# Weight rotation and feed-forward merged into one block, with the first batch's norm between the rotation's turns

**Trace summary.** How to read it: one execution, slowest core, us unless ns; L and a number is a source line. 1 busy time by engine, 2 the same in 40 slices (tenths; PEclk the granted TensorE clock), 3 DMA queues, 4 the chain that set the end, 5 groups by cost and what they waited for, 6 DMA issues and landing times. The chain is left out here.

```text
span 3270.4 us, 66365 instructions
## 1 busy us (share of the span) xinstructions
PE 2874.6 (88%) x24456; PEld 2399.4 (73%) x24456; DVE 2066.4 (63%) x3288; ACT 1362.6 (42%) x2498; POOL 1119.2 (34%) x1310
## 2 busy tenths in 40 slices
PE   0674648999999999999999999779999999999999
PEld 0673536787778777787777877538888888888888
DVE  7784669888888888889888888353322232222322
ACT  1113625555555555555555555353222232222321
POOL 3651304554455554555555555500000100000000
PEclk9999968999999999999999999889999999999999
DMA  2037723333333333333333333240000000000000
GB/s 59 0 52 195 233 57 105 108 105 96 105 104 111 104 101 102 105 113 102 104 102 102 116 102 103 78 155 14 14 14 27 14 14 14 14 27 14 14 14 14
DMA packets 132929, 247.71 MB, mean 76 GB/s; under 512 B 16000, under 2 KB 83200, under 8 KB 132352
## 3 DMA queue, kind: packets, MB, share of 16 engines
q1 hardware_dynamic: 130304, 234.78, 24.3%
q10 hardware_dynamic: 2304, 8.42, 0.7%
HBM read 195.96 MB, written 47.19 MB: 74 GB/s over the span
## 5 line engine op out<-in xcount | busy, mean ns | idle before, releaser
L985 PE MATMUL m_pi<-m_xn,w_hi 128*128 128x257 f16 x4608 | 816.7, 282 | 46.9 <-ACT m_sd L1185 28.7
L985 PE MATMUL m_pi<-m_xn,w_lo 128*128 128x257 f16 x2304 | 645.1, 280 | 0.0
L985 PEld LDWEIGHTS m_pi<-m_xn,w_hi 128*128 128x128 f16 x4608 | 443.6, 100 | 150.4 <-issue 40.5
L1303 DVE SCALAR_TENSOR_TENSOR m_acc<-m_xb,m_cw,m_acc 128x257 f32<-128x257 f32 x960 | 491.0, 578 | 98.6 <-ACT m_acc L1137 98.4
L1321 DVE TENSOR_TENSOR_SCAN m_dec<-m_dec,m_ident 128x386 f32<-128x386 f32 x512 | 459.8, 938 | 0.0
L1748 ACT ACTIVATE f_sg<-f_pg,ws_ug 128x257 f32<-128x257 f32 x256 | 122.1, 477 | 752.5 <-PE f_pg L1663 752.3
L1800 DVE SCALAR_TENSOR_TENSOR f_mid<-f_pu,ws_ug,f_sg 128x257 f32<-128x257 f32 x256 | 124.2, 485 | 461.3 <-PE f_pu L1663 461.3
L1663 PE MATMUL f_pg<-f_x,ug_hi 128*128 128x257 f16 x2048 | 358.7, 276 | 30.6 <-issue 23.7
L1663 PE MATMUL f_pu<-f_x,ug_hi 128*128 128x257 f16 x2048 | 360.0, 276 | 0.0
L1135 ACT ACTIVATE m_xb<-m_pi,m_vb,m_vm 128x257 f32<-128x257 f32 x320 | 180.3, 564 | 268.6 <-PE m_pi L985 265.5
L1663 PE MATMUL f_pu<-f_x,ug_lo 128*128 128x257 f16 x1024 | 282.2, 276 | 0.0
(11 more groups left out here) (244 smaller groups left out, 5469.7 us busy)
## 6 DMA issues: line engine op xcount, KB each, us to landing
m_dec<-scratch_a SPq DMA_DIRECT2D x128, 772.0 KB, 4.4
p_wst<-in_W_in SPq DMA_DIRECT2D x16, 576.0 KB, 5.7
m_rs<-scratch_rs SPq DMA_DIRECT2D x64, 129.0 KB, 3.4
p_hb<-scratch_h SPq DMA_DIRECT2D x16, 514.0 KB, 7.2
scratch_xn<-p_xsp ACTq DMA_DIRECT2D x16, 514.0 KB, 5.3
m_xn<-scratch_xn SPq DMA_DIRECT2D x16, 514.0 KB, 5.3
m_hb<-scratch_h SPq DMA_DIRECT2D x64, 128.5 KB, 4.8
scratch_h<-m_h SPq DMA_DIRECT2D x64, 128.5 KB, 3.9
```

Source lines behind the costliest of these rows:

```text
L985: ins = nc.tensor.matmul(dst, w(k), x(k), start=k == first and m == 0, stop=k == stop - 1 and m == 2)
L1303: STT(out=acc[:, slot, j, :], in0=xb[:, slot, j, k:k + L], scalar=cw[:, c + j, k:k + 1], in1=acc[:, slot, j, :], op0=ALU.mult, op1=ALU.add ...
```

**Old kernel.**

| what | us |
|---|---|
| time, median of 3 runs | 3272.61 |
| the profiled execution's own time | 3272.23 |
| its span in the trace | 3270.4 |
| rotation, first load issued to last low part written | 2119.04 to 2175.12 |
| first batch's load issued, landed | 2175.40, 2179.0 |
| GpSimd's sums of the tokens, 1.09 + 0.64 | 2179.10 to 2180.91 |
| mean's matmul; variance's matmul | 1.20; 1.23 |
| ScalarE before the root: table load, root | 1.28, 0.48 |
| VectorE's normalising multiply | 1.23 |
| ScalarE's high part of the input; GpSimd's low part | 1.06; 2.13 |
| gate's and up's first 12 matmuls, against 1.33 each later | 2.76, 2.05 |
| last matmul of the rotation, begun | 2169.6 |

**Task.**

```python
def _layernorm(x, axis=-1, eps=1e-05):
    m = jnp.mean(x, axis=axis, keepdims=True)
    v = jnp.var(x, axis=axis, keepdims=True)
    return (x - m) / jnp.sqrt(v + eps)

def _L0_ffn_ref(input, SU_ug, SU_dp, Wscale_ug, Wscale_dp, W_up, W_gate, W_down):
    HIDDEN, INTER, SCALE = 512, 2048, 64.0
    ...
    n = SU_ug.shape[0]
    x = input.reshape(-1, n)
    x = fwht(x * SU_ug) / SCALE
    x_up = x @ W_up.T * (Wscale_ug[:INTER] * SCALE)
    x_gate = x @ W_gate.T * (Wscale_ug[INTER:] * SCALE)
    x = jax.nn.silu(x_gate) * x_up
    x = fwht(x * SU_dp) / SCALE
    x = x @ W_down.T * (Wscale_dp * SCALE)
    return x.reshape(input.shape)
...
h = h + _L0_ffn_ref(_layernorm(h, axis=-1), ...)      # h is 16 x 257 x 512
```

**Change tried.** The rotation's instructions move into the block of `ffn_phase`, ahead of its batches. The first batch's norm is cut into steps that stand between turns (counted from 0): the mean's matmul and the centring behind turn 2, the square behind turn 3, the variance's matmul behind turn 5, the root and the normalising behind turn 6, the high part behind turn 8. The rotation uses the six banks of gate, up and down instead of eight, because the mean and the variance keep theirs. The Hadamard matrix and the first turn's weights are loaded first, then the scales; the first batch is loaded behind the second turn's weights. TensorE waits for the last low part before the first batch.

```diff
-def rotate_phase(nc, t, scratch, ffn):
-        ps = [ctx.enter_context(nc.psum_tensor(f"r_ps{i}", [P, 512], F32)) for i in range(8)]
...
 def ffn_phase(nc, t, scratch, keep, ffn, out):
...
+        rot = pu + pgt + pd
...
+        MEAN_AT, SQUARE_AT, VAR_AT, ROOT_AT, HIGH_AT = 2, 3, 5, 6, 8
+        def target(n, q, which):
+            kind, c = turns[n]
+            bank = rot[(4 * n + q) % 6]
...
         @block.sync
         def _(sp):
-            sp.dma_start(h1[:, 0, :, :], scratch["h1"][0]).then_inc(h1_in[0], 16)
+            sp.dma_start(had[:, :], t["hadamard"]).then_inc(had_in, 16)
+            for n, (kind, c) in enumerate(turns):
+                if n >= SLOTS:
+                    sp.wait_ge(rotated, 4 * (n - SLOTS + 1))
+                sp.dma_start(wst[:, n % SLOTS, :, :], scratch[kind + "_sum"][4 * c:4 * c + 4]
+                             .rearrange("c p n -> p c n")).then_inc(w_in[n % SLOTS], 16)
+                if n == 0:
+                    for dst, src in ((su, "SU_ug"), (sd_in, "SU_dp"), (ws_ug, "Wscale_ug"), (ws_dp, "Wscale_dp")):
+                        sp.dma_start(dst[:, :], t[src]).then_inc(small_in, 16)
+                if n == 1:
+                    sp.dma_start(h1[:, 0, :, :], scratch["h1"][0]).then_inc(h1_in[0], 16)
...
         @block.tensor
...
-            pe.wait_ge(consts, 1)
-            mean(0)
-            var(0)
+            pe.wait_ge(had_in, 16)
+            for n, (kind, c) in enumerate(turns):
+                s = n % SLOTS
+                pe.wait_ge(w_in[s], 16 * (n // SLOTS + 1))
+                for q in range(4):
+                    if 4 * n + q >= 6:
+                        pe.wait_ge(w_lo_done, 4 * n + q - 5)
+                    width = (UCOLS if kind == "ug" else 4 * DCOLS)
+                    nc.tensor.matmul(rot[(4 * n + q) % 6][:, :], had[:, :], wst[:, s, :, width * q:width * (q + 1)],
+                                     start=True, stop=True).then_inc(rotated, 1)
+                if n == MEAN_AT:
+                    mean(0)
+                if n == VAR_AT:
+                    var(0)
+            pe.wait_ge(w_lo_done, 4 * len(turns))
...
         @block.scalar
...
             act.wait_ge(consts, 1)
-            square(0)
-            deviation(0)
-            high(0, None)
+            act.wait_ge(scales, 4)
+            for n in range(len(turns)):
+                for q in range(4):
+                    act.wait_ge(rotated, 4 * n + q + 1)
+                    for hi, src, scale in target(n, q, "hi"):
+                        ins = A(hi, src, ACT.Identity, scale=scale)
+                    ins.then_inc(w_hi_done, 1)
+                if n == SQUARE_AT:
+                    square(0)
+                if n == ROOT_AT:
+                    deviation(0)
+                if n == HIGH_AT:
+                    high(0, None)
...
         @block.vector
...
             dve.wait_ge(consts, 1)
-            center(0, 0)
-            normalise(0)
+            TS = nc.vector.tensor_scalar
+            dve.wait_ge(small_in, 16 * 4)
...
+            dve.wait_ge(scales, 4)
+            for n in range(len(turns)):
+                for q in range(4):
+                    dve.wait_ge(w_hi_done, 4 * n + q + 1)
+                    for (lo, src, scale), (hi, _, _) in zip(target(n, q, "lo"), target(n, q, "hi")):
+                        ins = STT(out=lo, in0=src, scalar=scale, in1=hi, op0=ALU.mult, op1=ALU.subtract)
+                    ins.then_inc(w_lo_done, 1)
+                if n == MEAN_AT:
+                    center(0, 0)
+                if n == ROOT_AT:
+                    normalise(0)
...
-            rotate_phase(nc, t, scratch, ffn)
             ffn_phase(nc, t, scratch, keep, ffn, out)
```

More of the change, by code:

```diff
@@ L1597, in ffn_phase @@
         eps = sb("f_eps", [P, 1])
+        SLOTS = 4
+        NU, ND = 2 * NB // 4, NB // 4
+        had = sb("r_had", [P, P])
+        wst = sb("r_wst", [P, SLOTS, 4, PIECE])
+        su, sd_in = sb("r_su", [P, KT]), sb("r_sd", [P, IT])
         ws_ug, ws_dp = ffn["ws_ug"], ffn["ws_dp"]
@@ L1603, in ffn_phase @@
         pv = ctx.enter_context(nc.psum_tensor("f_pv", [P, 512], F32))
+        rot = pu + pgt + pd
+        small_in, scales, had_in = sem("r_small_in"), sem("r_scales"), sem("r_had_in")
+        w_in = [sem(f"r_w_in{i}") for i in range(SLOTS)]
+        rotated, w_hi_done, w_lo_done = sem("r_rotated"), sem("r_hi_done"), sem("r_lo_done")
+        turns = [("ug", c) for c in range(NU)] + [("down", c) for c in range(ND)]
+        MEAN_AT, SQUARE_AT, VAR_AT, ROOT_AT, HIGH_AT = 2, 3, 5, 6, 8
+        def target(n, q, which):
+            kind, c = turns[n]
+            bank = rot[(4 * n + q) % 6]
+            if kind == "ug":
+                return [(ffn["ug_" + which][:, q, 4 * c * UCOLS:4 * (c + 1) * UCOLS], bank[:, :], su[:, q:q + 1])]
+            v = bank[:, :].rearrange("p (c k n) -> p c k n", c=4, k=4)
+            return [(ffn["d_" + which][:, 4 * q + j, 4 * c * DCOLS:4 * (c + 1) * DCOLS].rearrange("p (c n) -> p c n", c=4),
+                     v[:, :, j, :], sd_in[:, 4 * q + j:4 * q + j + 1]) for j in range(4)]
         consts = sem("consts")
@@ L1785, in _ @@
             dve.wait_ge(consts, 1)
-            center(0, 0)
-            normalise(0)
+            TS = nc.vector.tensor_scalar
+            dve.wait_ge(small_in, 16 * 4)
+            TS(su[:, :], su[:, :], W_SCALE / float(np.sqrt(D)), None, ALU.mult).then_inc(scales, 1)
+            TS(sd_in[:, :], sd_in[:, :], W_SCALE / float(np.sqrt(INTER)), None, ALU.mult).then_inc(scales, 1)
+            TS(ws_ug[:, :], ws_ug[:, :], 1.0 / (X_SCALE * W_SCALE), None, ALU.mult).then_inc(scales, 1)
+            TS(ws_dp[:, :], ws_dp[:, :], 1.0 / W_SCALE, None, ALU.mult).then_inc(scales, 1)
+            dve.wait_ge(scales, 4)
[9 more added lines that the diff above has]
+                    normalise(0)
             def mid_low(n, j):
```

**Estimate beforehand.** Bound by the stretch from the rotation's first load to the first gate matmul, with TensorE busy without a break behind it; minus 22.2 plus 5.2 made minus 17, so 3255.6 us, range 3251 to 3261.

**After the run.** New time over old: 0.9944, so faster.

The changed kernel takes 3254.1 us (median of 5 runs, 3253.58 to 3254.98) against 3272.22 us (3271.05 to 3275.0) before: 18.1 us less, ratio 0.9944, 95% interval 0.993 to 0.9959.

A forecast was written before the change was run, and what follows sets the result against it.

The forecast's parts named there:

- main mechanism: Between the last down low part and the first gate matmul: the 19.7 us gap falls to about 0.3, minus 19.4.
- the loads: In the rotation: tokens in front of the third turn's weights plus 0.7 us, scales landing behind the weights plus 0.3.
- Earlier first weights: At the rotation's start: with only the Hadamard load ahead, about 1.8 of the 2.28 us issue delay goes.
- Full clock at the gate matmuls: At the first gate and up matmuls: half of the 2.1 us lost to a clock of 0.50 goes, minus 1.0.
- The norm's steps on VectorE: Between rotation turns: centring, reciprocal, multiply and root wait, 5.2 us, less 1.5 taken back by room per bank: plus 3.7.
- The variance's matmul: On TensorE between rotation turns: adds 0.5 us.
- Half a megabyte of tokens ahead of the third turn's weights: In the rotation's loads: costs up to 1.6 us at 330 GB/s where loads are just in time, plus 0.7.
- the late scales: In the rotation's loads: scales landing behind the weights cost plus 0.3 us.
- The six banks: In the rotation's turns: with later loads and crossed waits, stalls of about 2 us per turn, 3279 us; slower: chance 0.01.

**Why the prediction was right.**

The prediction was 3255.6 us, 17 us less; measured were 3254.1 and 18.1 less. Its main mechanism held. That the 17.0 us forecast came within 0.1 us of what the changed stage lost, 16.9, is in part luck: two gains of about 1 us each were lost to TensorE's clock, the mean's matmul (0.43) was left out, and the steps on VectorE (by 1.1), the loads (by 1.0) and the gap (by 0.3) came out better than forecast.

**The main cause, shown.** Before, from the last low part of the down weights to the first gate matmul 19.7 us passed with the first batch's load and norm alone on the chain; now it is 0.05 us. The prediction took 19.4 off for this. Of the 16.9 us that the changed stage (first load issued to first gate matmul) became shorter, about half comes from one block with early loads and half from the place between the turns: with the whole norm put behind the last turn, but the block merged and the tokens loaded early, the stage took 67.5 us, against 75.8 before and 58.9 with the change.

**Earlier first weights: minus 1.8 predicted, 1.75 measured, but mostly given back.** The first rotation matmul came 6.0 us behind the first issued load instead of 7.75. The prediction left out that TensorE starts there at 0.50 of its clock. It stayed so for 5.9 us of matmuls in the changed kernel, 4.0 before: about 1 us lost. Full clock came 11.9 us behind the first issued load in the changed kernel and 11.7 before, so the earlier start was spent at half clock; why it came no sooner is open. With the scales' loads put back in front, the first matmul came 2.0 us later and the rotation ended only 0.9 us later (each from the first issued load), and the kernel took 3253.7 us, no different in time.

**Full clock at the gate matmuls: minus 1.0 predicted, nothing measured.** This step failed. I took an idle time of 4 us and counted half. TensorE was idle for 5.1 us, the clock fell to 0.50 in it, and the first 24 gate and up matmuls took 4.86 us, against 4.81 before and 2.66 later in the loop. Six more 128x512 matmuls, their results unused, in that gap brought them to 2.76 us, so the idle time is the cause; the added work is free there (first rotation matmul to first gate matmul 53.0 us against 52.9). Six over two columns in its place did not keep the clock: TensorE then stood idle for 3.84 us, and the 24 took 4.92.

**The norm's steps on VectorE: plus 3.7 predicted, 2.6 measured.** The place was right, the size was not. I gave VectorE room of 0.1 us per bank, from its 0.75 us per low part against TensorE's 0.86. When four banks stood ready behind the normalising it wrote them in 2.64 us, 0.66 each, since one instruction starts before the other's recorded end; the room was 0.2. The centring (1.23) cost nothing that was seen. With root, normalising and high part put behind the last turn, the rotation took 50.2 us instead of 52.8, which is the 2.6, and the gap behind it 7.05 instead of 0.05, for 3256.1 us in all. Hiding 7 us of work cost 2.6. ScalarE's table load is part of that chain with 1.28 us. The Trainium skill, page "ScalarE: Activation LUTs", section "What ACT_TABLE_LOAD costs", adds some 1.38 us of draining to each load; the trace doesn't show it: from the end of the rotated weight's high part at 2151.68 to the root's start at 2152.99 are 1.31 us in all.

**The small terms.** The variance's matmul cost 0.43 (0.5 predicted), the mean's, which I had left out, 0.43 too. Half a megabyte of tokens ahead of the third turn's weights was to cost 0.7 and the late scales 0.3: neither did. TensorE waited for weights only at the very first matmul, and ScalarE's first high part came 2.16 us behind it, 2.14 before. The six banks cost nothing that was seen: with them and the norm out of the way the rotation took 49.2 us against 48.3, and the longer half clock is 1.0 of that. So the rotation grew by 4.5 (1.0 clock, 0.43, 0.43, 2.6), where 5.2 had been forecast for it.

**What is left.** The stage gives 16.9 us, the medians 18.1. The two traces differ by 18.7: 16.9 in the stage, 2.1 in front of it and minus 0.4 behind it, both in code that the change doesn't touch. Single runs of the kernel before lie between 3265 and 3275 us, so the 1.2 between stage and medians is within their scatter; its cause is not shown.

**What to carry to other kernels.**

A serial chain at a border between two phases, 19.7 us here, can be hidden almost whole if its inputs are there early: cut it into steps and put them between the turns of the phase before, where the engines have room, and read the price from the chain of waits, not from the sum of the steps (5 us of steps on VectorE's and ScalarE's chain cost 2.6). Where an engine of long matmul streams has to idle for some microseconds before the next stream, matmuls in the gap whose results nobody reads can keep its clock, if they fill the gap: six over 512 columns did, six over two columns didn't. And before a gain of a percent is put down to an edit, look at the waits at the ends of long loops: six matmuls more, doing nothing of use, moved this kernel by 20 to 24 us.

**What the runs showed of the hardware that was not expected.**

**Six matmuls added ahead of a loop changed what each of its jumps back costs.** Over two columns, with hardly any work in them, they took the changed kernel from 3254.1 to 3230.1 us (other chips; 24.5 us less in the traces' stretch of the loop) and the kernel before from 3268.6 to 3245.9 on one chip. Five kernels without added matmuls, among them three that only have the norm's steps or the loads in another place, all stood idle ten times at the loop's five jumps, for 22.7 to 23.7 us; the three with six more stood idle five times, for 8.8 to 9.4, whether over 512 columns or two. The loop is written the same in all; what the added matmuls change for it, as far as the programs show, is where its code lies in TensorE's program. One loop end in the timeline, TensorE's first gate matmuls with the idle time before them in brackets, in the changed kernel:

```profile
2438.89 0.39 PE L1612 MATMUL f_pg<-f_x,ug_hi 128*128 128x257 f16 x2 [2.05 <-issue]
...
2442.72 0.38 PE L1612 MATMUL f_pg<-f_x,ug_hi 128*128 128x257 f16 x1 [1.95 <-issue]
```

and with the six:

```profile
2436.04 0.39 PE L1612 MATMUL f_pg<-f_x,ug_hi 128*128 128x257 f16 x2 [1.86 <-issue]
```

The idle times also cost the clock. TensorE in stretches of 4 us (busy us and instructions, granted clock, DMA share, GB/s), the changed kernel:

```profile
2438.00:2442.00 4.00, 1.89 (x10) 0.67 0.82 255
2442.00:2446.00 4.00, 3.28 (x16) 0.50 0.05 16
2446.00:2450.00 4.00, 4.00 (x37) 0.97 0.00 0
```

and with the six:

```profile
2434.00:2438.00 4.00, 2.14 (x20) 1.00 0.60 177
2438.00:2442.00 4.00, 4.00 (x38) 1.00 0.25 90
2442.00:2446.00 4.00, 4.00 (x38) 1.00 0.00 0
```

From the first gate matmul to the end the changed kernel took 1075.9 us, with the six 1051.5: 24.5 less over five loop ends. The idle times fell by 13.5 us (22.9 to 9.4). Of the other 11 about 10 are matmuls at half clock: 17 to 21 at each of the five loop ends, 0.215 us apart instead of 0.111, and none with the six. At the end shown the clock had fallen at 2439.5, between the two idle times; at the other four the half clock is seen behind the second. The same stretch was 1075.6 in the kernel before and 1053.2 with its six, where one of the five single idle times, of 2.1 us, cost the clock too.

The Trainium skill, page "Runtime: NRT & Kernel Launch", section "Instruction fetch mechanics", says that an engine's instructions come in blocks by DMA, prefetched in order only, and that a taken branch to a block not at hand stalls the engine until it is fetched. That fits stalls that stand only behind the loop's jumps, carry no semaphore, and change with the code's place. The profile has a DMA queue named "instruction"; from 2210 to 3200 us it moved (packets, MB, share of 16 engines) in the changed kernel:

```profile
q8 instruction: 82, 1.34, 0.6%
```

and with the six:

```profile
q8 instruction: 79, 1.29, 0.6%
```

Counted from the first matmul after a jump it moved a packet at 0.8 to 1.7 us in both, and the next at 5.1 to 5.6 us in the changed kernel but at 12.7 to 12.9 with the six (at three of the five jumps of each). So the loading of instructions around the jump did change with the six. But the profile doesn't say which engine a packet is for, and a batch's store and load, 1.05 MB, also pass at the same jump and were in no run moved away from it. So the link of the stalls to blocks is argued; that six matmuls added ahead of the loop matter, and by how much, is shown.
